# One core, a graph network with a mixture of experts: the experts' tiles taken from three tables, in one block with the attention loop

**Profile.** The page is one execution under the profiler, slowest core; times in us unless marked ns, Lnnn a source line. Parts: engine busy times, 40 slices in busy tenths (PEclk is TensorE's granted clock), DMA queues, the critical chain, the costliest instruction groups (busy, mean ns, idle before and its releaser), DMA issues. The chain is left out here.

```text
span 1341.2 us, 23703 instructions
## 1 busy us (share of the span) xinstructions
PE 1007.3 (75%) x5701; PEld 691.9 (52%) x5701; DVE 1050.3 (78%) x4305; ACT 780.9 (58%) x1299; POOL 465.1 (35%) x420
## 2 busy tenths in 40 slices
PE   2699999367777777777777748999999922599980
PEld 1455555266666666666666647444444311366650
DVE  5758787989999999999999983879898946144433
ACT  1567777367777777777777703665555500255540
POOL 0000000275556666655555500000415042355550
PEclk9899999589999999999999967999999975699995
DMA  5289999699999000000000031000000006122226
GB/s 168 91 319 388 383 377 357 120 208 208 206 202 199 2 0 0 0 0 0 0 0 0 0 94 33 1 1 0 23 11 31 3 32 206 45 68 73 66 54 188
DMA packets 137692, 139.30 MB, mean 104 GB/s; under 512 B 7733, under 2 KB 117113, under 8 KB 137632
## 3 DMA queue, kind: packets, MB, share of 16 engines
q1 hardware_dynamic: 124576, 125.91, 35.2%
q0 software_dynamic: 4608, 8.47, 1.9%
q10 hardware_dynamic: 8448, 4.20, 1.1%
HBM read 85.43 MB, written 54.17 MB: 104 GB/s over the span
## 5 line engine op out<-in xcount | busy, mean ns | idle before, releaser
L614 POOL TENSOR_TENSOR work<-work 128x512 f32<-128x512 f32 x240 | 302.1, 1270 | 207.7 <-ACT work L571 202.8
L655 DVE SCALAR_TENSOR_TENSOR work<-ps,work 128x128 f32<-128x128 f32 x928 | 282.7, 345 | 0.2 <-issue 0.2
L541 PE MATMUL ps<-ident,work 128*128 128x128 f32 x960 | 154.0, 290 | 154.5 <-ACT work L580 150.5
L549 PE MATMUL ps<-wz,work 128*128 128x128 f32 x1920 | 246.7, 281 | 3.5 <-DVE X L671 2.2
L1232 PE MATMUL ps<-work 128*128 128x512 f32 x512 | 231.9, 602 | 10.0 <-DVE work L1337 9.7
L549 PEld LDWEIGHTS ps<-wz,work 128*128 128x128 f32 x1920 | 233.1, 195 | 7.3 <-issue 2.5
L680 DVE BATCH_NORM_STATS2 ps<-work 128x6 f32<-128x128 f32 x960 | 217.0, 293 | 3.7 <-ACT work L580 3.6
L571 ACT ACTIVATE work<-work 128x512 f32<-128x512 f32 x240 | 150.9, 630 | 103.6 <-DVE work L655 82.4
L541 PEld LDWEIGHTS ps<-ident,work 128*128 128x128 f32 x960 | 102.9, 143 | 199.5 <-ACT work L580 116.3
L1167 ACT ACTIVATE work<-mask 128x1024 bf16<-128x1024 int8 x128 | 133.6, 1055 | 87.6 <-DVE work L1337 86.2
L316 PE MATMUL ps<-work,conn 128*128 128x385 bf16 x1024 | 174.8, 331 | 7.5 <-DVE conn L385 5.8
(11 more groups left out here) (227 smaller groups left out, 964.3 us busy)
## 6 DMA issues: line engine op xcount, KB each, us to landing
work<-in_adj_dram SPq DMA_DIRECT2D x128, 512.0 KB, 5.8
xs_d<-work SPq DMA_DIRECT2D x36, 1040.0 KB, 16.9
work<-xs_d SPq DMA_DIRECT2D x80, 65.0 KB, 1.8
mask<-in_L_ffn_w_dram SPq DMA_DIRECT2D x2, 2048.0 KB, 11.5
mask<-y_d ACTq DMA_DIRECT2D x16, 256.0 KB, 5.5
x_d<-X SPq DMA_DIRECT2D x1, 2048.0 KB, 9.0
h_d<-work SPq DMA_DIRECT2D x1, 2048.0 KB, 8.7
out_dram<-X SPq DMA_DIRECT2D x8, 256.0 KB, 5.3
```

The costliest lines, as they stand in the source:

```text
L541: last = pe.transpose(ps[:, 4 + g % 2, b * P:(b + 1) * P], sN[:, g % 4, b, :], ident[:, :])
L549: last = pe.matmul(ps[:, g % 4, b * D:(b + 1) * D], sT[:, g % 4, b, :], wz[:, :], start=True, stop=True)
L614: pool.tensor_tensor(hN[:, rows(g), :], hN[:, rows(g), :], tN[:, g % 2, :, :], ALU.add).then_inc(g_ready, 1)
L655: ins = dve.scalar_tensor_tensor(hN[:, g * GB + b, :], ps[:, g % 4, b * D:(b + 1) * D], y, c100, ALU.mult, ALU.add)
```

**Old kernel.**

- median of 3 runs: 1345.29 us (1344.39 to 1346.05)
- profiled execution: 1343.01 us, span 1341.2 us
- PE, DVE, ACT, POOL busy: 75%, 78%, 58%, 35% of the span
- granted TensorE clock, mean: 0.928 of full speed
- attention loop c4: about 829 to 1081 us
- c5, c6 and the rest of c4: 1081 to 1155 us
- tile loop c7: 1155 to 1309 us
- results c8: 1318 to 1341 us

**Computes.**

```
x = x + L0_gnn(layernorm(x), adj)        # attention by counts of neighbours
x = x + L0_ffn(layernorm(x))             # 30 rounds of tanh, silu, layer norm, 128x128 product
x = x + L1_gnn(layernorm(x), adj)        # softmax over leaky_relu(wh1 + wh2.T) where adj > 0, times h
x = x + L1_ffn(layernorm(x))             # 16 experts, the best two for each row
```

```
probs = softmax(x @ gate_w + gate_b); take the top 2 of 16, weights normalised to sum 1
h1 = x @ w1[e]; h2 = x @ w2[e]           # 128 -> 256 each
out = sum over the two experts: weight * ((silu(h1) * h2) @ w3[e])   # 256 -> 128
```

**Patch.**

- **One block** holds the attention loop, the tile loop and the results: c4, c6, c7 and c8 are joined, and no barrier stands behind the attention loop.
- **The general path** (c5) stands in front of c4, behind an `If` on TensorE, ScalarE and VectorE; it needs no HBM copies any more, so c3 no longer stores X, H and the scores. For that, `finish` has one more VectorE instruction in part 3 (a product with `keep`).
- **Three tables**: `count_table(0)` runs on VectorE in supergroup 3, from step k = 102, on the counts of groups 0 to 3, and names 16 full tiles; `count_table(1)` on those of groups 0 to 5, again 16 full ones; `count_table(2)` names the remaining 47. `TILES` is 79.
- **Groups 6 and 7** (`finish`, `measure`, gating) run on VectorE, ScalarE, TensorE behind the pieces of tile steps 0 to 21, by lists of steps. POOL scatters the rows of groups 6 and 7 between the outputs of tile 15 and tile 16.
- SP loads the experts' weights in the loop (behind supergroup 1), then tiles: `RING` = 24, stores awaited in sets of four. PE has two waits more for each tile. The hidden rows' copy is on ScalarE for the first 26 tiles.
- `gate_weigh` comes ahead of `gate_allot`; `gate_allot` waits for the group's earlier scatter.
- Results: 8 buffers, so ScalarE issues all 16 loads at once, behind waits for all stores of outputs; no POOL drain stands between.

The diff, cut to its core (the functions that are only moved are left out):

```diff
-        def gate_root(dve, ch, S, g, part):
-            cut = row_cut(g)
+        def gate_root(dve, ch, S, g, part, groups=1):
+            cut = slice(g * GB, (g + groups) * GB)
...
+        def rows_of(n):
+            return rows_k[:, n % 2] if n < EARLY else rows_late[:, n - EARLY]
...
-        def gate_allot(dve, ch, S, n, skip):
+        def gate_allot(dve, ch, S, n):
             dve.wait_ge(S["rank_psum"], n + 1)
+            if n >= 2:
+                dve.wait_ge(S[f"scattered{n % 2}"], n // 2 * GK * 16)
...
-                sp.dma_start(x2_d.rearrange("(b p) d -> p b d", p=P), X[:, :, :]).then_inc(saved, 16)
...
-                sp.wait_ge(saved, 64)
+                sp.wait_ge(saved, 32)
...
-            BEST_AT, INDEX_AT, HOT_AT, RANK_AT, EXP_AT, ALLOT_AT, WEIGH_AT = 24, 25, 26, 27, 30, 30, 32
+            BEST_AT, INDEX_AT, HOT_AT, RANK_AT, EXP_AT, ALLOT_AT, WEIGH_AT = 24, 25, 26, 27, 28, 30, 29
+            ACT_TURNS = 26
+            END_AT = 2 * NB + 30 + GAP + 2
+            LATE_TURN, LATE_TAKE, LATE_SCORE = (11, 12), (12, 13), (13, 14)
+            LATE_RANK, LATE_EXP = (16, 19), (17, 19)
...
+                sp.wait_ge(m_ready, 3 * NB)
+                for t in range(TILES):
+                    if t in PHASE_AT:
+                        ph = PHASE_AT.index(t)
+                        sp.wait_ge(tables, ph + 1)
+                        for q in range(2):
+                            sp.wait_ge(near_s[f"scattered{q}"], PHASE_FROM[ph] // 2 * GK * 16)
+                    if t >= RING:
+                        sp.wait_ge(y_out[t % RING // OUT_SET], y_count(t))
...
+                for step in range(TILES + 3):
+                    if step < TILES:
+                        take_x(step)
+                    if 0 <= step - 1 < TILES:
+                        silu(step - 1)
+                    if 0 <= step - 2 < ACT_TURNS:
+                        take_hidden(step - 2)
+                    if 0 <= step - 3:
+                        take_out(step - 3)
+                    for n in range(EARLY, NG):
+                        if step == LATE_TAKE[n - EARLY]:
+                            gate_take(act, near_s, n)
+                        if step == LATE_EXP[n - EARLY]:
+                            gate_exp(act, near_s, n)
...
+                for t in range(TILES):
+                    if t == 16:
+                        gate_scatter(pool, near_s, EARLY, EARLY)
+                        gate_scatter(pool, near_s, EARLY + 1, EARLY + 1)
+                    pool.wait_ge(o_ready, t + 1)
+                    pool.indirect_dma_start(
...
+                def turn_x(n):
+                    pe.wait_ge(xs_in[n % RING // IN_SET], (n // RING + 1) * IN_SET * 16 if n < TILES // 2 * 2
+                               else (n // RING * IN_SET + 1) * 16)
+                    if n >= 2:
+                        pe.wait_ge(xsT_ready, n - 1)
+                        if n >= 5:
+                            pe.wait_ge(o_ready, n - 4)
...
+                def down(n, e):
+                    hidden_ready(n)
+                    pe.wait_ge(xsT_ready, min(n + 4, TILES))
...
+                for step in range(TILES + 3):
+                    if 0 <= step - 1 < TILES:
+                        gate(step - 1)
+                    if ACT_TURNS <= step - 2 < TILES:
+                        take_hidden(step - 2)
+                    late(step)
```

More of the change, by code:

```diff
@@ L804, in gate_root @@
             if part == 0:
-                for b in range(g * GB, (g + 1) * GB):
+                for b in range(g * GB, (g + groups) * GB):
                     ch.add(dve.bn_aggr(mv[:, b, :], st6[:, b, :]))
@@ new lines, in network, with m @@
+        HID = 256
+        PHASE_AT = (0, 16, 32)
+        PHASE_FROM = (2 * SUP, 3 * SUP, NG)
+        TILES = K * N // P + NE - 1
+        PHASE_TILES = (16, 16, TILES - 32)
+        RING = 24
+        IN_SET, OUT_SET = 2, 4
+        at = [QUARTER]
+        def m(shape, dt, size):
+            n = size
+            for x_ in shape:
+                n *= x_
+            v_ = view(mask, at[0], shape, dt, size)
+            at[0] += (n + 63) // 64 * 64
+            return v_
+        w12 = view(mask, 0, [NE, 2 * HID], F32, 4)
@@ new lines, in _ @@
+                for i in range(RING // OUT_SET):
+                    act.wait_ge(y_out[i], y_total(i))
+                for q in range(2):
+                    act.wait_ge(near_s[f"scattered{q}"], NG // 2 * GK * 16)
+                for g in range(NG):
+                    for k in range(K):
+                        at_row = k * N + g * GR
+                        act.dma_start(result[:, g, k, :, :], y_d[at_row:at_row + GR, :].rearrange(
+                            "(b p) d -> p b d", p=P)).then_inc(y_in[g // SUP], 16)
@@ L1240, in _, with load_expert @@
                         gating(k)
-                for h in range(SUP):
-                    turn(NSUP - 1, h)
                 for k in range(LAST, LAST + NB):
                     gating(k)
+                AHEAD = 2
+                experts = {}
+                def load_expert(n):
+                    if n in PHASE_AT:
+                        pe.wait_ge(tables, PHASE_AT.index(n) + 1)
+                    _, values = nc.values_load_multi_w_load_instructions(
+                        eid[0:1, n:n + 1], engines=(pe.engine,), min_val=0, max_val=NE - 1,
+                        skip_runtime_bounds_check_because="they are counts of at most NE firsts, less one")
+                    experts[n] = values[0]
@@ L1348, in _ @@
                         gating(k)
+                        if 0 <= k - END_AT < 5:
+                            count_table(0, k - END_AT)
                 for k in range(LAST, LAST + NB):
                     gating(k)
[L1351 to L1361 removed]
@@ L1810, in _ @@
                     dve.wait_ge(taken, g + 1)
[L1811 to L1819 removed]
+                    dve.tensor_tensor(xg, xg, result[:, g, 1, :, :], ALU.add).then_inc(summed, 1)
```

843 lines of the change are left out of this document (389 added, 454 removed).

**Forecast.** A chain of waits between attention loop and tiles, with no full engine, was taken as the bound there. Terms 1092.7 + 157.0 + 22.6 gave 1272.3 against the profiled 1341.2, −68.9; carried to the median, 1276 us, range 1260 to 1294.

**Outcome.** Run time went down by 4.9%.

The kernel after takes 1279.22 us (median of 4 runs, 1278.65 to 1280.00), the kernel before beside it 1345.32 (1344.39 to 1346.05): ratio 0.951, 95% interval 0.949 to 0.953. In a later set the same kernel gave 0.953 (0.951 to 0.954). The forecast was 1276.0 with a range from 1260 to 1294. The profiled span is 1276.9 us against a sum of 1272.3.

A forecast was written before the change was run, and what follows sets the result against it.

The forecast's parts named there:

- the named case: Whole kernel: the author's own forecast of 1276 us, chance 0.48, with its own bounds from 1266 to 1286.
- Ahead of the loop's end: Up to the attention loop's end: general path +5.2, clock +1, removed work −0.3, first table +5.0, `keep` +0.6; end at 1092.7 us.
- The 1 us for a low clock: Attention loop's start: PE's longer rest lets the low clock reach further in, +1 us, between nothing and 3.4.
- Tiles 0 to 20: First tile steps, followed by VectorE's late pieces: step 14 at 27.5 us and step 20 at 41 us behind the loop's end.
- E: The predicted time of the attention loop's end, 1092.7 us, from which later steps are counted.
- The four table loads: ScalarE, steps 17 and 19: two loads around each late Exp, 5.1 us in all, about half absorbed, +1.5 for each Exp.
- The stall at tile 32: PE waits for the late scatters and tile 32's load: 3.5 us, between 0 and 8, and +1 for the clock.
- The results: Final stage: 23.6 us as before, less 1 because all 16 loads are issued at once (between 0 and −3).
- The late work hides better: Rival, 0.17: buffers' lead takes the first table, no stall at tile 32, PE at 1.66: −3 −3.5 −3 −3, about 1263 us.
- POOL late: Rival, 0.16: slower scatters beside VectorE's work, and results wait for POOL's queue: +2 +2 +5.4, about 1285 us.
- The clock stays low: Rival, 0.09: half clock behind the loop's end, at tile 32 and at the loop's start: +10, about 1287 us.
- The others: Rivals: groups 6 and 7 hold PE before the first tiles, 0.03, about 1331 us; half clock throughout, 0.02, 1406 us.

The follow-up runs named there:

- e_barrier: Kernel after without the general path's jump and body, its block kept empty so the engines still meet; ratio 0.948 to the kernel before.
- e_tanh: Kernel after with Tanh in place of Exp for the weights of the two late row groups; ratio 0.950 to the kernel before.
- e_noseven: Kernel after without the eight late scatters of the last row group, all 79 tiles still run; 1273.12 us beside 1279.77.
- e_four: Kernel after with a fourth table, so tiles 32 to 39 wait for seven groups' scatters and tiles from 40 for all; 1272.94 us beside 1279.77.
- e_res: Kernel after with the sixteen result loads split between ScalarE's and SyncE's queues; ratio 0.951 to the kernel before.
- e_pack: Kernel after with result rows renumbered so that loads move 2 KB runs in place of 512 B; ratio 0.950 to the kernel before.
- e_best2: e_best plus a result-load semaphore for each row group and the first table spread over steps 119 to 125 and behind the loop; 1262.43 us, ratio 0.940.
- e_best: Kernel after with fourth table, Tanh for late groups, result loads on two queues and packed result rows together; 1263.92 us, ratio 0.941 to the kernel before.
- e_count: Kernel after with the first table's five parts moved to loop steps 119 to 123; ratio 0.951 to the kernel before.
- e_nofar: Kernel after without the general path, its jump and its block barriers; 1272.82 us, ratio 0.947 to the kernel before.

**Why the prediction came out as it did.**

The range held the time and the named case was the one that came, with its number 3.2 us, 0.25%, too low. The profiled span missed the sum by 4.6 us; by the rounded parts that is +1.4 until tile 32, +1.1 from there to the last scatter, −0.2 to the first result load, +2.4 in the results.

- **Ahead of the loop's end.** Predicted 1092.7, measured 1092.05. The general path's block, +5.2, was 5.4 between the meetings, and leaving it out gave 5.4 (5.0 of them the jump, e_barrier). The first product came 6.7 us later, where 5.9 was put together (5.2, 1 for the clock, −0.3). The 1 us for a low clock that reaches further into the loop isn't shown: PE's products ran at a granted clock of 0.50 for 3.4 us before (831.3 to 834.7 us) and, behind a rest of 9.1 us in place of 3.8, for 3.0 us in the kernel after (837.7 to 840.8). From the first product to the loop's end it is 4.2 us longer than before, where the first table and `keep` were priced at 5.6. The table's own steps, 102 to 106, take 13.8 us and took 10.3 before: 3.6 us, where the sum has 5.0. Both errors are under 2 us and of opposite sign.
- **Tile 0** starts 0.15 us behind the start of the loop's last copies, where I had 1.5.
- **Tiles 0 to 20** hold: step 14 at 1118.6 (predicted 1120.2), step 20 at 1132.8 (1133.7). How step 14 was reached can't be followed in the prediction, though: its VectorE terms add up to 22.7 us behind E, or 29.2 with `gate`'s 0.5 a step beside them, and it says 27.5; measured are 26.5. So the place was nearly right, and the sum that led to it is not shown. The four table loads came where they were expected, of 1.28 us each. Their cost was put at 3 us and is 3.8 of tile time by e_tanh. Nothing is lost beside them: the first load starts 0.02 us behind the last work, and the Silu behind the second starts 0.01 us behind that load's end.
- **Late scatters**: 1134.6 to 1155.9, predicted 1134.0 to 1156.1.
- **The stall at tile 32** is the one step of the tile part that was mis-sized. I had 3.5 us and 1 us for the clock; from tile 31 to tile 32 it was 6.33 us, 4.6 above a step, and the half clock behind it cost 2.0. e_noseven and e_four give both back; the whole time falls by 6.7 and 6.8 us, in e_four with the 1.8 us for the fourth count already paid.
- **Tiles 34 to 78**: 44 steps between 1166.76 and 1242.58 us, 1.72 each, as predicted, with no wait for a load. POOL ended last only by the steps of the last tile.
- **The results** failed most: 22.6 us predicted, 25.0 measured. I took 1 us off the 23.6 of before because all loads can be issued at once. That step was wrong: with 8 buffers nothing holds them back any more, and yet the 16 issues take 13.3 us, as they did before (1317.6 to 1330.9 us). Where the time goes is shown by two edits: a second issuing queue gives 2.0 us (e_res), larger packets 4.4 (e_pack).
  That the stage even got 1.4 us longer lies behind the last load. It lands 19.4 us behind the first issue before and 19.5 us in the kernel after. But one semaphore now stands for the loads of two row groups, so two groups' additions are left at that point and not one. VectorE's first addition of the last group before, and of the last two groups in the kernel after:

```profile
1337.05 0.69 DVE L1809 TENSOR_TENSOR X<-X,mask 128x512 f32<-128x512 f32 x1 [1.31 <-DMA mask<-y_d]
```
```profile
1271.45 0.69 DVE L1826 TENSOR_TENSOR X<-X,mask 128x512 f32<-128x512 f32 x1 [2.67 <-DMA mask<-y_d]
...
1272.79 0.68 DVE L1826 TENSOR_TENSOR X<-X,mask 128x512 f32<-128x512 f32 x1
```

  The last group's additions start 19.4 and 20.9 us behind the first load, and from there it is 4.1 us to the end in both. No run changes this alone. e_best2 has a semaphore for each group; its last group's additions start 1.1 us sooner than in e_best, and the stage ends no sooner. POOL's drain hid itself, as forecast: it takes 7.7 us from 1248.9 us on, the first load is issued within it, at 1251.92 us, and nothing waits for it.
- **The rivals.** "The late work hides better": of its four parts the first came in half, 1.4 of the 3 us for the first table; the other three did not come, and there was more stall, not less. "POOL late": the loads didn't wait for a drain, 2.16 us from the last scatter to the first load. "The clock stays low": true for one or two tiles behind tile 32, 2 to 3.3 us, not 10; behind the loop's end the clock stayed at 1.00. The others didn't come.

**What to carry to other kernels.**

When a list of work is released in stages, set each stage by what is certain at that time: asking for the last producer one stage too early cost 6.7 us here, nearly a third of it in the clock behind the wait. Where a stage's DMA share is at 0.9, as in the results here (0.89), look at the packet size before the issue order: packets of 2 KB for 512 B gave 4.4 us, a second issuing queue 2.0. And judge an edit worth 2 us at its own stretch, from a start inside the kernel, as the rest of the program can move by as much from one profile to the next.

**What the runs showed of the hardware.**

- PE, from 1092 to 1155 us at a mean granted clock of 1.00 in the kernel after, rested for 4.4 us in front of tile 32, and the next 3.7 us were at 0.54; in e_count, behind a rest of 4.6 us, the next 6.7 us were at 0.50 and 0.54. In e_noseven, without that rest, tiles 31 and 32 ran at 1.00. The waits of steps 14 to 22 of the kernel after, 1.1 us at the longest, lie in a stretch (1118.6 to 1136.0 us) that stayed at 1.00.
- In the kernel after the load of 1.28 us ahead of the first late Exp started 0.02 us behind ScalarE's last work, and Silu ran 0.01 us behind the end of the next load. Each of the two late Exps had such a load ahead of it and one behind it; in e_tanh, with Tanh in their place, there was none.
- The jump over a body that isn't run cost 5.0 us, with three engines that carry it (ScalarE idle for 5.98 us in the kernel after, 0.95 in e_barrier): 4.0 us were the branch of TensorE's queue, where ScalarE's and VectorE's took 0.05 and 0.06. The block around it, empty, cost 0.3 us (0.95 in e_barrier, 0.62 in e_nofar).
- In the kernel after the 256 KB loads from HBM in 512 B pieces were issued 0.83 us apart on average and moved 252 GB/s with the stores beside them; in e_pack, in 2 KB pieces, 0.53 us and 305 GB/s.
